# Two cross-attention layers: earlier first pairs, staged keys, and other banks in the first and last steps

## The chip, the cores and the metric

One core of a Trainium2 chip runs the whole program. The metric is the device time of one execution in microseconds. Before the change it was 1169.17 us, the median of three runs (1168.26 to 1172.04).

## The reference, cut to what matters

Two cross-attention layers follow each other. The input x has 2 batches of 2048 rows of 512 channels, the context 2 batches of 128 rows of 1024 channels; there are 16 heads of 64.

```python
q = x @ Wq;  k = ctx @ Wk;  v = ctx @ Wv              # 16 heads of 64
logits = einsum('bhqd,bhkd->bhqk', q, k) * 0.125
logits = logits + col_bias                            # -20 * (1 - mask) in the columns of two token sets
probs = softmax(logits, axis=-1)
out = einsum('bhqk,bhkd->bhqd', probs, v) @ Wo + bo
x = out + x                                           # then the same again with the second layer's weights
```

## The kernel before, in words

Each float32 matrix is split into a high and a low part (the rounded value and the rest), and each projection is three matmuls: high by high, low by high, high by low. ScalarE (ACT) makes the high parts, VectorE (DVE) the low ones.

**The stage of keys and values.** The loop at L434 to L467 runs over 2 layers of 16 weight tiles of 512 KB: tiles 0 to 7 of a layer are for the keys (24 matmuls of 256 columns each, PSUM banks 0 to 3), tiles 8 to 15 for the values (12 matmuls of 512 columns, banks 4 to 7). The list TILES (L184) sets the order of all loads and splits and puts the four tiles of the first layer's Wq among them, after every tile n with n % 8 == 5. Four staging buffers and four slots for the split parts stand between the loads and TensorE (PE): a tile is split only when PE is done with the tile four before it in its layer's order (L612), and a load is issued only when the split of four tiles before is done (L234). At tile 9 of each layer ACT and DVE evict the keys, as high and low parts (L618, L808), into qb and qa; SyncE (SP) stores them to DRAM at tiles 12 and 14 (L316). Keys and values of one batch are loaded back later by load_k and load_v. The values leave PSUM after tile 15, for the first layer at tile 1 of the next (L629, L798). The first 512 columns of x are loaded at list position 12 (L304).

Since the keys pass through qa and qb, nothing may write these before the key stores have landed: ACT and DVE wait for that ahead of the first query (L627, L796), and GpSimd (POOL) ahead of its two fills (L909).

**The steps.** The second part goes through 16 chunks of 512 columns (8 in each layer) with 8 pairs of heads each, so 128 pairs k. `STEPS` runs from -2 to 137, and every engine has its own in-order program of it. On PE, step k does: logits_a(k+1), logits_b(k), probs_v(k-1), each fourth step denominators, the first half of an output unit, turn_maxima(k+1), the second half, project_q(k+3). Pair k moves as follows: project_q (L431, 12 matmuls) fills the query bank; ACT's q_hi (L595) and DVE's q_lo (L765) evict it into qa and qb; SP copies 32 rows within qa and from qa to qb (dup_q, L350 and L352); logits_a (L484) gives logits; DVE takes maxima of blocks (L822); PE turns them (L507) into an idle logits bank; DVE reduces and negates (L830); SP copies the row into qb (max_row, L359); logits_b (L497) adds the low parts and the negated maxima; ACT takes the exponential (L652); probs_v (L517) multiplies by the values. ACT and POOL fold the probabilities (L663, L923); every fourth step PE sums them into denominators (L526), DVE takes reciprocals (L848), SP spreads them (L372), DVE multiplies (L841, six steps after the pair began); o_high (L677) and o_low (L930) split the result for the output projection (L535), which is done in units u = k - 10 of 12 matmuls, one output tile and one half of the contraction each. add_out (L850) adds each unit into res with the bias or the earlier half; store_y stores.

Query pairs use bank 0 alone (only pair 1 uses bank 1), so project_q(k) waits for the eviction of pair k - 1 (L422). Output units use bank 1 alone before the last chunk; in the last chunk they take six banks in turn. The last four units (u from 124) are done at once in the last step, with the contraction outside and the tiles inside. The residual of each chunk is loaded into res, which is free only once the chunk before it is stored. In steps 2 to 9 the eight slices of Wo are split (L687, L867), and at step 5 the next chunk of x (L602, L758).

Of the kernel before, what the change touches and what calls it, by code (L numbers as in the profile page):

```python
# [12 lines left out]
P = 128  # L13
# [4 lines left out]
def two_cross_attentions(nc, xT, ctxT, masks, Wk, Wv, Wq0, Wq1, Wo, bo, idx, yT):  # L18
# [30 lines left out]
    kh_d = nc.dram_tensor("kh_d", (LAYERS * B, P, PAIRS * T), F32, kind="Internal").ap()  # L49
    kl_d = nc.dram_tensor("kl_d", (LAYERS * B, P, PAIRS * T), F32, kind="Internal").ap()  # L50
# [5 lines left out]
    with ExitStack() as ctx:  # L56
# [45 lines left out]
        k_hi = qb[:, :, :, :].rearrange("p a b n -> p (a b n)")  # L102
        k_lo = qa[:, :, :, :].rearrange("p a b n -> p (a b n)")
# [62 lines left out]
        bcl_in = [sem(f"bcl_in{i}") for i in range(4)]  # L166
# [15 lines left out]
        K_STORES = 2 * B  # L182
# [48 lines left out]
        def _(sp):  # L231
# [30 lines left out]
            def load_k(c, half):  # L262
                lb = c // CPB
                heads = slice(half * 8, half * 8 + 8)
                ms = slice(half * 4 * T, (half + 1) * 4 * T)

                need(sp, lg_done, 2 * (PAIRS * (c - 1) + 4 * half + 4))
                sp.dma_start(ka[EXT:P, heads, :].bitcast(F32),
                             ext_d[c // NCH, :, :].unsqueeze(1).to_broadcast([R, 8, T])).then_inc(ka_in[half], 16)
                for dst, k_d, at, rows, done in ((ka, kh_d, 0, slice(0, D), ka_in), (ka, kl_d, D, slice(0, HALF), ka_in),  # L270
                                                 (kb, kh_d, 0, slice(0, D), kb_in), (kb, kl_d, D, slice(HALF, D), kb_in)):
                    n = rows.stop - rows.start
                    to = dst[at:at + n, heads, :].rearrange("d (m h) t -> d h m t", h=2).bitcast(F32)
                    for h in range(2):
                        sp.dma_start(to[:, h, :, :], k_d[lb, h * D + rows.start:h * D + rows.stop, ms]  # L275
                                     .rearrange("d (m t) -> d m t", t=T)).then_inc(done[half], 16)

            def load_v(c, half):
                need(sp, pv_done, PAIRS * (c - 1) + 4 * half + 4)
                cs = slice(half * 512, (half + 1) * 512)  # L280
                sp.dma_start(v[:, cs], v_d[c // CPB, :, cs]).then_inc(v_in[half], 16)

            def load_res(c, t):

                need(sp, y_out[t], 16 * c)
                src, col = x_source(c)
                sp.dma_start(res[:, t, :], src[t * P:(t + 1) * P, col:col + Q]).then_inc(r_in[t], 16)

            def store_y(u):
# [4 lines left out]
                sp.dma_start(dst[t * P:(t + 1) * P, col:col + Q], res[:, t, :]).then_inc(y_out[t], 16)  # L294

            def load_slice(n):

                need(sp, sl_lo, n - WBUF + 1)
                sp.dma_start(w_st[:, n % WBUF, :, :], slice_source(n)).then_inc(sl_in[n % WBUF], 16)

            for n in range(4, len(TILES)):
                w_load(n)
                l, w = TILES[n]
                if n == 12:  # L304
# [11 lines left out]
                if l is not None and w in (W_TILES - 4, W_TILES - 2):  # L316

                    part, dst, split = (k_hi, kh_d, k_hi_done) if w == W_TILES - 4 else (k_lo, kl_d, k_lo_done)
                    sp.wait_ge(split, 4 * (l + 1))
                    for b in range(B):  # L320
                        sp.dma_start(dst[l * B + b, :, :].rearrange("p (m t) -> p m t", t=T),
                                     part.rearrange("p (m b t) -> p m b t", b=B, t=T)[:, :, b, :].bitcast(F32))\
                          .then_inc(k_out, 16)
                if l == 1 and w == 3:

                    sp.wait_ge(k_out, 16 * K_STORES)
                    sp.wait_ge(ext_out, 16 * LAYERS)
                    sp.wait_ge(pool_c, 8)
                    load_k(0, 0)
                if l == 1 and w == 5:  # L330

                    sp.wait_ge(v_out, 16 * B)
                    load_v(0, 0)
            load_k(0, 1)
            load_v(0, 1)
            sp.wait_ge(sup_out, 16 * 4)
            sp.wait_ge(pool_c, POOL_CONSTS)
            for buf in range(2):
                load_sup(0, buf)

            sp.wait_ge(k_out, 16 * K_STORES * LAYERS)
            sp.wait_ge(v_out, 16 * B * LAYERS)
            sp.wait_ge(w_lo_done, len(TILES))
# [18 lines left out]
            def spread(k):  # L362
# [3 lines left out]
                if k >= LAST - 4:  # L366
                    sp.wait_ge(x_lo_done, XT * TOTAL)
                    dst, done = x_f[:, i, :], bcl_in[i]
# [5 lines left out]

            for k in STEPS:
# [30 lines left out]
                if PAIRS <= k < LAST + PAIRS and s < XT:  # L406
                    load_res(c - 1, s)
            store_y(LAST - 1)
# [5 lines left out]
        def _(pe):  # L414
            def project_q(k):
# [17 lines left out]

            for l in range(LAYERS):  # L434
                for w in range(W_TILES):
                    n, kk, sl = l * W_TILES + w, w % KTL, w % 4
                    if n == KV - 1:


                        pe.wait_ge(k_lo_done, 4 * LAYERS)  # L440
                        pe.wait_ge(w_lo_done, len(TILES) - 1)
                        project_q(0)
# [25 lines left out]

            pe.wait_ge(consts, DVE_CONSTS)
            pe.wait_ge(pool_c, POOL_CONSTS)  # L470

            def logits_a(k):
                c, i, buf = k // PAIRS, k % PAIRS, k % 2
                if c % CPB == 0 and i % 4 == 0:
                    pe.wait_ge(ka_in[i // 4], 16 * 5 * (c // CPB + 1))
                if i < 2:
                    pe.wait_ge(sup_in[buf], 16 * (c + 1))

                pe.wait_ge(dupa_in[buf], 16 * (k // 2 + 1))
                need(pe, p_done, 2 * (k - 2) + 2)  # L480
                need(pe, mrow_done, k)
                for h in range(2):
                    pe.wait_ge(qhi_done, 2 * k + h + 1)
                    pe.matmul(lg_ps[buf][h][:, :], ka[:, 2 * i + h, :], qa[:, buf, h, :], start=True, stop=False,  # L484
                              skip_group_check=True).then_inc(lga_done, 1)

            def logits_b(k):
                c, i, buf = k // PAIRS, k % PAIRS, k % 2
                if c % CPB == 0 and i % 4 == 0:
                    pe.wait_ge(kb_in[i // 4], 16 * 4 * (c // CPB + 1))  # L490

                pe.wait_ge(dupb_in[buf], 16 * (k // 2 + 1))
                pe.wait_ge(mrow_in[buf], 16 * (k // 2 + 1))
                pe.wait_ge(mred_done, 2 * k + 2)
                for h in range(2):
                    pe.wait_ge(qlo_done, 2 * k + h + 1)
                    pe.matmul(lg_ps[buf][h][:, :], kb[:, 2 * i + h, :], qb[:, buf, h, :], start=False, stop=True,  # L497
                              skip_group_check=True).then_inc(lg_done, 1)

            def turn_maxima(k):  # L500
                free = lg_ps[(k + 1) % 2][0]
                if k == 0:
                    pe.wait_ge(v_done, 4 * LAYERS)

                need(pe, p_done, 2 * (k - 1) + 1)
                pe.wait_ge(mred_done, 2 * k + 2)
                pe.transpose(free[0:32, 0:P], mred[:, k % 2, :], ident[:, :]).then_inc(mt_done, 1)  # L507

            def probs_v(k):
                c, i = k // PAIRS, k % PAIRS  # L510
                if c % CPB == 0 and i % 4 == 0:
                    pe.wait_ge(v_in[i // 4], 16 * (c // CPB + 1))
                pe.wait_ge(p_done, 2 * k + 2)
                need(pe, oun_done, k)
                for h in range(2):
                    hd = 2 * i + h
                    mm = pe.matmul(pv_ps[h * D:(h + 1) * D, :], v[:, hd * D:(hd + 1) * D], probs[:, k % 2, h, :],  # L517
                                   start=True, stop=True)
                mm.then_inc(pv_done, 1)

            def denominators(n):

                pe.wait_ge(fold_done, 8 * n + 8)
                need(pe, rec_done, n)
                for j in range(4):
                    mm = pe.matmul(sum_ps[32 * j:32 * j + 32, :], ssel[:, :], fold[:, j, :], start=True, stop=True)  # L526
                mm.then_inc(sum_done, 1)

            def project_out(u, tiles, kks):
                c, hf = u // PAIRS, u % PAIRS // 4  # L530
                for kk in kks:
                    pe.wait_ge(o_done, PAIRS * c + 4 * hf + kk + 1)
                    for t in tiles:
                        for n, (wt, oo) in enumerate(((wo_hi, o_hi), (wo_lo, o_hi), (wo_hi, o_lo))):
# [436 lines left out]
```

## Time and profile before

| what | value |
|---|---|
| median of three runs | 1169.17 us |
| the profiled execution's own time | 1173.99 us |
| its span, first to last instruction | 1172.2 us |
| mean granted TensorE clock | 0.993 |
| PE busy / weight loads | 96% / 67% |
| DVE, ACT, POOL busy | 68%, 58%, 48% |
| DMA, mean over the span | 138 GB/s |

Busy times are shares of the span. Matmuls overlap, so that a matmul which is listed with 0.39 us may have its successor start after 0.23. Idle time stands in square brackets, with what ended it.

### The profile page before, as it was taken

To read this page: it belongs to the slowest core of one execution; us is meant where nothing else is said; L and a number is where in the kernel's file an instruction comes from. 1 tells how busy PE (TensorE), PEld (TensorE's weight loads), DVE (VectorE), ACT (ScalarE), POOL (GpSimd) and SP (SyncE) were. 2 spreads that over 40 slices of the span, in tenths; PEclk is the share of its full clock that TensorE was granted. 3 is DMA by queue.
4 is the path that set the end of the run, shared out by engine and by line. 5 is a ranking of instruction groups with operands and counts; after the bars stand their busy time and mean duration, and the time that the engine had idled before them with its cause. 6 is when DMAs were issued, how large, how long until landed. Compare 5 with 4: busy or idle time off the path is not lost.

```text
span 1172.2 us, 16954 instructions
## 1 busy us (share of the span) xinstructions
PE 1127.7 (96%) x5056; PEld 783.6 (67%) x5056; DVE 794.3 (68%) x1098; ACT 680.7 (58%) x1166; POOL 558.9 (48%) x400
## 2 busy tenths in 40 slices
PE   6997888999999999999999999999999999999988
PEld 6896545666666666766666666676666666666656
DVE  7563487767676567777786777767676766667763
ACT  4452585656555565656665666656565656656551
POOL 1001354555555454555655465555454554555562
PEclk9998899999999999999999999999999999999999
DMA  8887355354454536364655656363556445463534
GB/s 257 289 280 210 91 119 132 78 154 92 126 148 117 162 83 163 74 155 108 180 146 140 171 122 156 74 162 82 145 124 174 102 115 132 98 145 82 121 72 134
DMA packets 100776, 161.65 MB, mean 138 GB/s; under 512 B 18384, under 2 KB 42064, under 8 KB 100688
## 3 DMA queue, kind: packets, MB, share of 16 engines
q1 hardware_dynamic: 99712, 158.42, 52.9%
q10 hardware_dynamic: 912, 2.12, 0.5%
q8 instruction: 43, 0.70, 0.2%
q14 instruction: 45, 0.37, 0.1%
q0 software_dynamic: 64, 0.03, 0.0%
HBM read 69.75 MB, written 23.13 MB: 79 GB/s over the span
## 4 chain that ended last, share of the span: by engine, by line
PE 89%; DMA 4%; DVE 3%; SPq 2%; issue 2%; POOL 1%; ACT 1%; DVEq 0%; ACTq 0%; POOLq 0%
PE bank L535 30%; PE bank L431 29%; PE bank L517 9%; PE bank L484 5%; PE bank L497 5%; PE bank L454 4%; PE bank L526 3%; PE bank L464 2%; DMA qa<-qa 2%; SPq L275 1%; PE bank L507 1%; DVE qb L765 1%; DMA res<-Wv 1%; DVE mred L822 1%; DMA res<-Wk 1%
## 5 line engine op out<-in xcount | busy, mean ns | idle before, releaser
L923 POOL TENSOR_TENSOR fold<-fold,probs 64x512 f32<-64x512 f32 x256 | 378.9, 1480 | 476.6 <-ACT fold L663 457.6
L822 DVE TRANSPOSE_TENSOR_REDUCE mred<-bank 128x16 f32<-128x512 f32 x256 | 167.8, 693 | 164.1 <-PE bank L484 163.0
L595 ACT CAST qa<-bank 64x512 fp32r<-64x512 f32 x256 | 148.7, 581 | 223.9 <-PE bank L431 220.7
L535 PE MATMUL bank<-o_hi,wo_hi 128*128 128x512 f32 x512 | 224.0, 438 | 3.4 <-DVE res L861 1.9
L535 PE MATMUL bank<-o_lo,wo_hi 128*128 128x512 f32 x512 | 201.5, 393 | 0.0
L535 PE MATMUL bank<-o_hi,wo_lo 128*128 128x512 f32 x512 | 200.4, 391 | 0.0
L930 POOL TENSOR_TENSOR o_lo<-o_f,o_hi 128x512 fp32r<-128x512 f32 x128 | 170.8, 1335 | 34.0 <-ACT o_hi L677 16.1
L535 PEld LDWEIGHTS bank<-o_hi,wo_hi 128*128 128x128 f32 x512 | 96.0, 187 | 129.0 <-issue 73.8
L765 DVE TENSOR_TENSOR qb<-bank,qa 64x512 fp32r<-64x512 f32 x256 | 171.2, 669 | 6.9 <-ACT qa L595 3.0
L677 ACT CAST o_hi<-o_f 128x512 fp32r<-128x512 f32 x128 | 79.5, 621 | 159.8 <-DVE o_f L841 159.4
L663 ACT COPY fold<-probs 64x512 f32<-64x512 f32 x256 | 158.5, 619 | 11.3 <-PE bank L526 5.8
L431 PE MATMUL bank<-x_hi,wq_hi 128*128 128x512 f32 x512 | 141.9, 399 | 7.7 <-DVE qb L765 7.7
L652 ACT ACTIVATE probs<-bank 128x512 f32<-128x512 f32 x256 | 138.9, 595 | 10.6 <-PE bank L497 7.2
L431 PE MATMUL bank<-x_hi,wq_lo 128*128 128x512 f32 x512 | 139.4, 395 | 0.0
L517 PE MATMUL bank<-probs,v 128*64 128x512 f32 x512 | 138.1, 618 | 0.0
L431 PE MATMUL bank<-x_lo,wq_hi 128*128 128x512 f32 x512 | 137.9, 391 | 0.0
L841 DVE TENSOR_TENSOR o_f<-o_f,bc 128x512 f32<-128x512 f32 x124 | 129.2, 1042 | 0.0
L848 DVE RECIPROCAL rec<-bank 128x512 f32<-128x512 f32 x32 | 107.4, 3357 | 21.9 <-DMA bc<-rec 21.2
L431 PEld LDWEIGHTS bank<-x_hi,wq_hi 128*128 128x128 f32 x512 | 96.5, 190 | 30.4 <-issue 9.2
L431 PEld LDWEIGHTS bank<-x_hi,wq_lo 128*128 128x128 f32 x512 | 97.8, 191 | 21.5
L535 PEld LDWEIGHTS bank<-o_lo,wo_hi 128*128 128x128 f32 x512 | 96.1, 188 | 22.5
L431 PEld LDWEIGHTS bank<-x_lo,wq_hi 128*128 128x128 f32 x512 | 97.0, 190 | 20.8 <-DVE x_lo L758 0.3
(82 smaller groups left out, 1198.9 us busy)
## 6 DMA issues: line engine op xcount, KB each, us to landing
bc<-rec SPq DMA_DIRECT2D x124, 256.0 KB, 3.6
qa<-qa SPq DMA_DIRECT2D x128, 128.0 KB, 2.2
qb<-qa SPq DMA_DIRECT2D x128, 128.0 KB, 2.3
x_f<-xT SPq DMA_DIRECT2D x32, 256.0 KB, 3.3
res<-xT SPq DMA_DIRECT2D x32, 256.0 KB, 3.6
x_d<-res SPq DMA_DIRECT2D x32, 256.0 KB, 3.4
x_f<-x_d SPq DMA_DIRECT2D x32, 256.0 KB, 3.3
res<-x_d SPq DMA_DIRECT2D x32, 256.0 KB, 3.4
```

The costliest lines, as they stand in the source:

```text
L431: mm = pe.matmul(q_bank(k)[:, :], wt[:, i, t, :], xx[:, t, :], start=(n == 0), stop=(n == 3 * XT - 1))
L517: mm = pe.matmul(pv_ps[h * D:(h + 1) * D, :], v[:, hd * D:(hd + 1) * D], probs[:, k % 2, h, :], start=True, stop=True)
L535: mm = pe.matmul(out_bank(u + t)[:, :], wt[:, hf, u % 4 + t, kk, :], oo[:, 4 * hf + kk, :], start=(kk == 0 and n == 0), stop=(kk == 3 and ...
L595: nc.scalar.copy(qa[0:D, buf, h, :], q_bank(k)[h * D:(h + 1) * D, :]).then_inc(qhi_done, 1)
L652: nc.scalar.activation(probs[:, k % 2, h, :], lg_ps[k % 2][h][:, :], ACT.Exp).then_inc(p_done, 1)
L663: nc.scalar.copy(fold[h * D:(h + 1) * D, k % 4, :], probs[(1 - h) * D:(2 - h) * D, k % 2, h, :])\
L765: nc.vector.tensor_tensor(qb[0:D, buf, h, :], q_bank(k)[h * D:(h + 1) * D, :], qa[0:D, buf, h, :], ALU.subtract).then_inc(qlo_done, 1)
L822: nc.vector.tensor_reduce(mred[:, buf, 16 * h:16 * h + 16], lg_ps[buf][h][:, :].rearrange("p (b q) -> p b q", q=32), AX_X, ALU.max, apply_ ...
L841: nc.vector.tensor_tensor(o_f[:, k % OBUF, :], o_f[:, k % OBUF, :], by, ALU.mult).then_inc(on_done, 1)
L848: nc.vector.reciprocal(rec[:, :], sum_ps[:, :]).then_inc(rec_done, 1)
L923: nc.gpsimd.tensor_tensor(fold[at, k % 4, :], fold[at, k % 4, :], probs[at, k % 2, h, :], ALU.add).then_inc(fold_done, 1)
L930: nc.gpsimd.tensor_tensor(o_lo[:, i, :], o_f[:, k % OBUF, :], o_hi[:, i, :], ALU.subtract).then_inc(o_done, 1)
```

## The change

- Keys are evicted two tiles later (tile 11 of each layer) and into own buffers: the high parts into the three buffers of w_st and one of o_f, the low parts into probs. They are stored in four pieces of 256 KB each, at tiles 14 and 15, in another order in DRAM. qa and qb are free from the start, so POOL fills them at the start.
- The first two query pairs are projected after tiles 11 and 12 of the second layer's value tiles, logits_a(0) follows tile 13, turn_maxima(0) tile 14 and project_q(2) the last one; the steps then begin at 0. project_q(0) waits for all 36 tiles to be split.
- Up to pair 12, queries use banks 0 and 1 in turn and wait for the eviction of pair k - 2. From unit 118 on, output units use banks 1, 0, 2, 3, 4, 5 in turn.
- Wq tiles follow tiles 9, 13, 17 and 21; x is loaded at position 20 of the list; load_k and load_v of the first chunk's second half come at tiles 9 and 11 of the second layer; the first layer's values are evicted at tile 3.
- The last chunk's residual is loaded into x_f at step 120. The last four units are done one after another, each with its contraction inside. The last two reciprocal spreads go to fold.

```diff
-        k_hi = qb[:, :, :, :].rearrange("p a b n -> p (a b n)")
-        k_lo = qa[:, :, :, :].rearrange("p a b n -> p (a b n)")
+        k_hi = [w_st[:, m, :, :].rearrange("p a n -> p (a n)") for m in range(WBUF)] + [o_f[:, 5, :]]
+        k_lo = [probs[:, m // 2, m % 2, :] for m in range(4)]
...
-            if n % 8 == 5:
-                TILES.append((None, n // 8))
+            if n in (9, 13, 17, 21):
+                TILES.append((None, (n - 9) // 4))
...
-        STEPS = range(1 - AHEAD, LAST + UNIT)
+        STEPS = range(LAST + UNIT)
+        ALT = UNIT + AHEAD - 1
         def q_bank(k):
-            return out_ps if k == 1 else q_ps
+            return out_ps if k % 2 and k < ALT else q_ps
+        def turn_bank(k):
+            return q_ps if k == 0 else lg_ps[(k + 1) % 2][0]
+        ROUND = LAST - UNIT
         def out_bank(u):
-            if u // PAIRS < TOTAL - 1:
-                return out_ps
-            return (out_ps, q_ps, banks[2], banks[3], banks[4], banks[5])[u % PAIRS % 6]
+            return out_ps if u < ROUND else banks[(1, 0, 2, 3, 4, 5)[(u - ROUND) % 6]]
+        def res_tile(u):
+            c, t = u // PAIRS, u % 4
+            return x_f[:, t, :] if c == TOTAL - 1 else res[:, t, :]
...
-                if n == 12:
+                if n == 20:
                     sp.wait_ge(c_lo_done, 4)
                     for t in range(XT):
                         load_x(0, t)
...
+                if k == LAST - PAIRS:
+                    for t in range(XT):
+                        load_res(TOTAL - 1, t)
...
-                if k == 1:
+                if k < 2:
                     pe.wait_ge(k_lo_done, 4 * LAYERS)
-                else:
-                    need(pe, qhi_done, 2 * (k if k != 2 else 1))
-                    need(pe, qlo_done, 2 * (k if k != 2 else 1))
+                if k == 0:
+                    pe.wait_ge(w_lo_done, len(TILES))
+                if k == 2:
+                    pe.wait_ge(mrow_done, 1)
+                before = k - 2 if k <= ALT else k - 1
+                need(pe, qhi_done, 2 * before + 2)
+                need(pe, qlo_done, 2 * before + 2)
...
+                    if l == 1 and w == KTL + 3:
+                        project_q(0)
+                    if l == 1 and w == KTL + 4:
+                        project_q(1)
+                    if l == 1 and w == KTL + 5:
+                        pe.wait_ge(consts, DVE_CONSTS)
+                        pe.wait_ge(pool_c, POOL_CONSTS)
+                        logits_a(0)
+                    if l == 1 and w == KTL + 6:
+                        turn_maxima(0)
+            project_q(2)
...
-                whole = u >= 0 and u < LAST - 4
-                if whole:
+                if u >= 0:
                     before_out(u)
-                    project_out(u, [0], [0, 1])
+                    project_out(u, (0, 1))
                 if ok(k + 1):
                     turn_maxima(k + 1)
-                if whole:
-                    project_out(u, [0], [2, 3])
-                if u == LAST - 4:
-                    before_out(u)
-                    project_out(u, range(4), range(4))
+                if u >= 0:
+                    project_out(u, (2, 3))
...
-                if l is not None and w == KTL + 1:
+                if l is not None and w == KTL + 3:
                     act.wait_ge(w_used, l * W_TILES + KTL)
                     if l:
                         act.wait_ge(k_out, 16 * K_STORES * l)
                     for m in range(4):
-                        nc.scalar.mul(k_hi[:, m * 512:(m + 1) * 512], banks[m][:, :], SCALE).then_inc(k_hi_done, 1)
+                        nc.scalar.mul(k_hi[m].bitcast(F32R), banks[m][:, :], SCALE).then_inc(k_hi_done, 1)
...
-                    act.wait_ge(k_out, 16 * K_STORES * LAYERS)
                     q_hi(0)
+                    q_hi(1)
...
-                if k >= LAST - 4:
-                    dve.wait_ge(bcl_in[k % 4], 16)
-                    by = x_f[:, k % 4, :]
+                if k >= LAST - 2:
+                    dve.wait_ge(bcl_in[k % 2], 16)
+                    by = fold[:, k % 2, :]
```

## Rows read from the trace of the kernel before

**Rows 1.** Page, busy us (share of the span) x instructions
```profile
PE 1127.7 (96%) x5056; PEld 783.6 (67%) x5056; DVE 794.3 (68%) x1098; ACT 680.7 (58%) x1166; POOL 558.9 (48%) x400
```
**Rows 2.** Busy time by stretch: us, each engine (instructions), granted clock, DMA share, GB/s
```profile
81.47:114.08 32.61, 27.39 (x122) 22.38 (x121) 13.46 (x15) 12.50 (x17) 3.62 (x2) 0.96 0.71 210
114.08:131.33 17.25, 14.37 (x41) 9.62 (x41) 7.28 (x13) 5.30 (x10) 2.54 (x2) 0.68 0.23 61
131.33:185.06 53.73, 43.78 (x187) 25.81 (x185) 40.02 (x57) 41.81 (x74) 28.84 (x20) 1.00 0.51 125
185.06:194.30 9.24, 8.22 (x27) 5.46 (x28) 5.90 (x9) 4.40 (x8) 2.53 (x2) 0.82 0.38 102
194.30:1138.93 944.63, 934.89 (x4087) 631.32 (x4085) 660.57 (x917) 573.72 (x1007) 507.38 (x354) 1.00 0.52 126
```
**Rows 3.** Timeline of PE: start us, us, line, tile, count [idle before, releaser]
```profile
103.25 0.39 PE L464 MATMUL bank<-o_hi,wo_hi 128*128 128x512 f32 x1
...
105.97 1.07 PE L431 MATMUL bank<-x_hi,wq_hi 128*128 128x512 f32 x4
...
114.08 1.19 PE L484 MATMUL bank<-qa,ka 128*128 128x512 f32 x2 [5.22 <-DMA qa<-qa]
...
116.47 2.04 PE L431 MATMUL bank<-x_hi,wq_hi 128*128 128x512 f32 x4
...
131.32 0.28 PE L507 MATMUL bank<-ident,mred 128*32 128x128 f32 x1
```
**Rows 4.** Timeline of ACT and DVE: the split of the last value tile
```profile
98.90 1.05 ACT L613 CAST o_hi<-o_f 128x1024 fp32r<-128x1024 f32 x1 [3.68 <-DMA o_f<-Wv]
...
99.98 1.23 DVE L777 TENSOR_TENSOR o_lo<-o_f,o_hi 128x1024 fp32r<-128x1024 f32 x1 [3.51 <-ACT o_hi L613]
```
**Rows 5.** Timeline of one step in order: PE, ACT, DVE
```profile
137.41 0.28 PE L507 MATMUL bank<-ident,mred 128*32 128x128 f32 x1
...
138.60 1.17 PE L431 MATMUL bank<-x_hi,wq_hi 128*128 128x512 f32 x4 [0.90 <-DVE qb L765]
...
141.44 0.62 PE L484 MATMUL bank<-qa,ka 128*128 128x512 f32 x2
141.64 1.19 ACT L595 CAST qa<-bank 64x512 fp32r<-64x512 f32 x2 [1.38 <-PE bank L431]
...
141.94 1.31 DVE L822 TRANSPOSE_TENSOR_REDUCE mred<-bank 128x16 f32<-128x512 f32 x2 [0.95 <-PE bank L484]
...
143.50 0.28 PE L507 MATMUL bank<-ident,mred 128*32 128x128 f32 x1
```
**Rows 6.** Page, DMA issues: KB each, us from issue to landing
```profile
qa<-qa SPq DMA_DIRECT2D x128, 128.0 KB, 2.2
```
**Rows 7.** Timeline of DVE: the second reciprocal
```profile
179.78 3.36 DVE L848 RECIPROCAL rec<-bank 128x512 f32<-128x512 f32 x1 [1.80 <-DMA bc<-rec]
```
**Rows 8.** Timeline of PE behind it
```profile
185.05 0.27 PE L507 MATMUL bank<-ident,mred 128*32 128x128 f32 x1 [2.95 <-DVE mred L822]
186.34 1.97 PE L431 MATMUL bank<-x_hi,wq_hi 128*128 128x512 f32 x4 [1.02 <-DVE qb L765]
```
**Rows 9.** Busy time by stretch, columns as in rows 2: the key and value stage
```profile
35.00:40.00 5.00, 5.00 (x26) 4.23 (x26) 3.62 (x6) 4.25 (x7) 0.00 (x0) 1.00 0.25 82
...
45.00:80.00 35.00, 34.37 (x236) 31.73 (x235) 21.80 (x21) 18.80 (x21) 0.00 (x0) 1.00 0.99 332
```
**Rows 10.** Timeline of PE at the end
```profile
1143.02 0.50 PE L535 MATMUL bank<-o_hi,wo_hi 128*128 128x512 f32 x1 [1.08 <-DVE res L861]
...
1146.84 0.50 PE L535 MATMUL bank<-o_hi,wo_hi 128*128 128x512 f32 x1 [0.78 <-DVE res L861]
...
1168.52 0.39 PE L535 MATMUL bank<-o_lo,wo_hi 128*128 128x512 f32 x1
```
**Rows 11.** Timeline of DVE at the end: the last chunk's first add
```profile
1153.24 0.75 DVE L856 SCALAR_TENSOR_TENSOR res<-bank,bo_s,res 128x512 f32<-128x512 f32 x1 [5.86 <-DMA res<-x_d]
```
**Rows 12.** Timeline of POOL at the end: the last o_low
```profile
1160.63 1.29 POOL L930 TENSOR_TENSOR o_lo<-o_f,o_hi 128x512 fp32r<-128x512 f32 x1 [1.34 <-ACT o_hi L677]
```

More of the change, by code:

```diff
@@ L165, in two_cross_attentions @@
         bc_in = [sem(f"bc_in{i}") for i in range(2)]
-        bcl_in = [sem(f"bcl_in{i}") for i in range(4)]
+        bcl_in = [sem(f"bcl_in{i}") for i in range(2)]
         on_done = sem("on_done")
@@ L315, in _ @@
                                          part[a * MR // 2:(a + 1) * MR // 2, :].bitcast(F32)).then_inc(sup_out, 16)
[L316 to L322, printed above, removed]
+                if l is not None and w in (W_TILES - 2, W_TILES - 1):
+                    part, dst, split = (k_hi, kh_d, k_hi_done) if w == W_TILES - 2 else (k_lo, kl_d, k_lo_done)
+                    for m in range(4):
+                        sp.wait_ge(split, 4 * l + m + 1)
+                        sp.dma_start(dst[l, :, 2 * m:2 * m + 2, :, :].rearrange("p m b t -> p (m b t)"), part[m])\
                           .then_inc(k_out, 16)
                 if l == 1 and w == 3:
-                    sp.wait_ge(k_out, 16 * K_STORES)
                     sp.wait_ge(ext_out, 16 * LAYERS)
-                    sp.wait_ge(pool_c, 8)
+                    sp.wait_ge(pool_c, POOL_CONSTS)
                     load_k(0, 0)
-                if l == 1 and w == 5:
-                    sp.wait_ge(v_out, 16 * B)
+                if l == 1 and w == 6:
                     load_v(0, 0)
[L334 to L343, printed above, removed]
+                    sp.wait_ge(sup_out, 16 * 4)
+                    for buf in range(2):
+                        load_sup(0, buf)
+                if l == 1 and w == 9:
+                    load_k(0, 1)
+                if l == 1 and w == 11:
+                    load_v(0, 1)
             def dup_q(k):
@@ L432, in project_q, with logits_a @@
                 mm.then_inc(q_done, 1)
+            def logits_a(k):
+                c, i, buf = k // PAIRS, k % PAIRS, k % 2
+                if c % CPB == 0 and i % 4 == 0:
+                    pe.wait_ge(ka_in[i // 4], 16 * 5 * (c // CPB + 1))
+                if i < 2:
+                    pe.wait_ge(sup_in[buf], 16 * (c + 1))
+                pe.wait_ge(dupa_in[buf], 16 * (k // 2 + 1))
+                need(pe, p_done, 2 * (k - 2) + 2)
+                need(pe, mrow_done, k)
+                if k == 1:
+                    pe.wait_ge(v_done, 4 * LAYERS)
+                for h in range(2):
+                    pe.wait_ge(qhi_done, 2 * k + h + 1)
+                    pe.matmul(lg_ps[buf][h][:, :], ka[:, 2 * i + h, :], qa[:, buf, h, :], start=True, stop=False,
+                              skip_group_check=True).then_inc(lga_done, 1)
@@ new lines, in logits_b @@
+            def logits_b(k):
+                c, i, buf = k // PAIRS, k % PAIRS, k % 2
+                if c % CPB == 0 and i % 4 == 0:
+                    pe.wait_ge(kb_in[i // 4], 16 * 4 * (c // CPB + 1))
+                pe.wait_ge(dupb_in[buf], 16 * (k // 2 + 1))
+                pe.wait_ge(mrow_in[buf], 16 * (k // 2 + 1))
+                pe.wait_ge(mred_done, 2 * k + 2)
+                for h in range(2):
+                    pe.wait_ge(qlo_done, 2 * k + h + 1)
+                    pe.matmul(lg_ps[buf][h][:, :], kb[:, 2 * i + h, :], qb[:, buf, h, :], start=False, stop=True,
+                              skip_group_check=True).then_inc(lg_done, 1)
@@ new lines, in turn_maxima, with probs_v @@
+            def turn_maxima(k):
+                if k == 0:
+                    pe.wait_ge(qhi_done, 2)
+                    pe.wait_ge(qlo_done, 2)
+                need(pe, p_done, 2 * (k - 1) + 1)
+                pe.wait_ge(mred_done, 2 * k + 2)
+                pe.transpose(turn_bank(k)[0:32, 0:P], mred[:, k % 2, :], ident[:, :]).then_inc(mt_done, 1)
+            def probs_v(k):
+                c, i = k // PAIRS, k % PAIRS
+                if c % CPB == 0 and i % 4 == 0:
+                    pe.wait_ge(v_in[i // 4], 16 * (c // CPB + 1))
+                pe.wait_ge(p_done, 2 * k + 2)
+                need(pe, oun_done, k)
+                for h in range(2):
+                    hd = 2 * i + h
+                    mm = pe.matmul(pv_ps[h * D:(h + 1) * D, :], v[:, hd * D:(hd + 1) * D], probs[:, k % 2, h, :],
+                                   start=True, stop=True)
+                mm.then_inc(pv_done, 1)
@@ new lines, in denominators, with project_out @@
+            def denominators(n):
+                pe.wait_ge(fold_done, 8 * n + 8)
+                need(pe, rec_done, n)
+                for j in range(4):
+                    mm = pe.matmul(sum_ps[32 * j:32 * j + 32, :], ssel[:, :], fold[:, j, :], start=True, stop=True)
+                mm.then_inc(sum_done, 1)
+            def project_out(u, kks):
+                c, hf, t = u // PAIRS, u % PAIRS // 4, u % 4
+                for kk in kks:
+                    if t == 0 or c == TOTAL - 1:
+                        pe.wait_ge(o_done, PAIRS * c + 4 * hf + kk + 1)
+                    for n, (wt, oo) in enumerate(((wo_hi, o_hi), (wo_lo, o_hi), (wo_hi, o_lo))):
+                        mm = pe.matmul(out_bank(u)[:, :], wt[:, hf, t, kk, :], oo[:, 4 * hf + kk, :],
+                                       start=(kk == 0 and n == 0), stop=(kk == 3 and n == 2))
+                if kks[-1] == 3:
+                    mm.then_inc(out_done, 1)
@@ L467, in _ @@
                     mm.then_inc(w_used, 1)
[L469 to L534, printed above, removed]
-                            mm = pe.matmul(out_bank(u + t)[:, :], wt[:, hf, u % 4 + t, kk, :], oo[:, 4 * hf + kk, :],
-                                           start=(kk == 0 and n == 0), stop=(kk == 3 and n == 2))
-                        if kk == 3:
-                            mm.then_inc(out_done, 1)
```

151 lines of the change are left out of this document (84 added, 67 removed).

## The prediction

> **What bounds the kernel now.** I read the page's busy times first: PE is busy for 1127.7 of 1172.2 us [rows 1], so at most 44.5 us of idle time is to be had, and beside it what matmuls lose at half clock. The busy time by stretch says where both are [rows 2]. From 194.3 to 1138.9, nearly all steps, PE idles for 944.6 - 934.9 = 9.7 us at full clock; the code of these steps stays as it is. The rest lies in the first 194 us and in the end: from 81.5 (the second layer's last key tile is done) to 114.1 PE is busy 27.4 of 32.6 us; from 114.1 to 131.3 it idles 2.9 us and the granted clock is 0.68; from 131.3 to 185.1, the steps that have no output unit yet, PE is busy 43.8 of 53.7 us; the stretch after it shows a clock of 0.82. Then I read the timeline of PE in these stretches [rows 3, 5, 8, 10].
>
> **The hand-over from values to steps.** Before, PE does query pair 0 and the last value tile, then pair 1 from 105.97, and then stands for 5.22 us until the copy within qa has landed, since SP waits for the value stores ahead of it. Then logits_a(0), the maxima and pair 2 follow one upon the other, with pairs 2 and 3 mostly at half clock: pair 2's first four matmuls take 2.04 us where they take 1.07 at 105.97 [rows 3]. turn_maxima(2) is at 131.32. I work out the same event for the new order, from 81.47 on. A value tile and a query pair are 12 matmuls of the same size; 105.97 - 103.25 = 2.72 us each [rows 3].
> - Tiles 8 to 11: 4 x 2.72, to 92.4.
> - Added wait: project_q(0) needs all 36 tiles split, and tile 15's slot is that of tile 11, which PE has just left. ACT 1.05, DVE 1.23 [rows 4] and three short hand-overs of 0.03 to 0.05: 2.4 us, to 94.8. Everything on PE is queued behind it; this is a real cost of the change, inside the sum.
> - Pair 0, tile 12, pair 1, tile 13: 4 x 2.72, to 105.7; logits_a(0), two matmuls, 0.5, to 106.2; tile 14 and turn_maxima(0), to 109.0; tile 15 and pair 2, to 114.5. The eviction of pair 0 (1.19 [rows 5]) and the copy (2.2 [rows 6]) lie beside tile 12 and pair 1, and the maxima (1.31 [rows 5]) beside tile 14: the 5.22 us is hidden. If that cover were gone it would be back.
> - logits_a(1), logits_b(0), 1.0, to 115.5; turn_maxima(1) needs the first exponential, which on ACT is behind the eviction of pair 2, 1.2 + 0.6 from 114.5: 116.4, so a wait of 0.9. Pair 3, to 119.3; logits_a(2), to 119.7. logits_b(1) wants the row of maxima: 1.31 of maxima from 115.1, about 1.4 of q_lo (two operations of the size of pair 1's halves), 0.3 of reduction, then 0.1 and a landing as in [rows 6]: 120.3. logits_b(1) and probs_v(0), 1.5: turn_maxima(2) at 121.8.
> That is 131.3 - 121.8 = 9.5 us earlier. The wait for tile 15 has two ends: 2.4, and what its load does (it ended ACT's wait at 98.90 before [rows 4], which would be 98.90 + 2.3 - 94.8 = 6.4 us more). I take 2.4: in the new order only one pair of key stores, 1 MB, is ahead of that load, and the load of keys that stood there is moved ahead by four tiles.
>
> **Two query banks.** In the steps without output, project_q waits for the eviction of the pair before: 0.90 us in the step shown, from 137.41 to 143.50, 6.09 us [rows 5]. Six of the eight steps up to 185.05 have such a wait. With two banks it falls. What is late next? The row of maxima lands about 5.3 us after its logits_a, and its turn on PE comes 5.1 + 0.5 after it: just in time. In one of the six steps (that with the split of x) DVE is the limit and the gain is nothing; nor does it help before 185.05, where reciprocals wait 1.80 us for a spread and take 3.36 [rows 7], and PE 2.95 [rows 8]. So 5 x 0.95 = 4.8 us. Bounds: nothing, if ACT and DVE hold every step; and 53.7 - 43.8 = 9.9 us, at which no wait of PE would be left [rows 2] (ACT with 41.8 and DVE with 40.0 busy are then as full as PE). I take 4.8, since it is read from single waits.
> Behind 185.05 the wait of 1.02 for q_lo falls too [rows 8], and its restart: 1.2 us. The half clock there I leave (2.95 us of idle remains): if it went, 1.7 us more.
>
> **Keys, x and the order of loads.** Key evictions at tile 9 made ACT wait for the last key tile, so no split and no new load: the DMA share is 0.25 from 35 to 40, and 0.99 from 45 to 80, at 332 GB/s [rows 9]. At tile 11 that wait is gone, and the loads run ahead by some 4 us x 0.75 x 0.33 MB = 1.0 MB. Against it, x (1.05 MB), more than one Wq tile (0.52) and the keys and values of the second half (1.2) are moved into the full stretch, 2.8 MB or 8.4 us at 332 GB/s. But loads have up to two and a half tiles of lead when it begins, 6 us, while before they had lost most of it. 1.0 MB is 3 us: 3 + 6 covers 8.4, barely. PE idled in that stretch for 35.00 - 34.37 = 0.63 us [rows 9]. I take it as gone, gain 0.6; the ends are a gain of 0.6 and a loss of 6.
> The stores of keys have the same bytes in pieces of 256 KB, with 2 KB instead of 512 B rows. The full stretch ran at 332 GB/s with no transfer above 512 KB [rows 9]. The Trainium skill says otherwise (DMA: Bandwidth & Descriptors, Measured): one should batch to 1 MiB or more for three quarters of the peak; it has 138 GB/s at 64 KB and 341 at 1 MB. By an estimate between these, some 250 GB/s at 256 KB, a layer's 2.1 MB of stores would take 2 us more, and these would go to the late tiles below.
> POOL's fills, SP's eight store issues instead of four and the waits moved inside load_k lie beside value tiles; four residual loads at step 120 cost SP some 2 us in a step of 7.7, where only copies for the next pair follow: nothing on the path.
>
> **The end.** Unit 119 waits 1.08 us and unit 120 0.78 us for DVE to empty bank 1, behind the reciprocals [rows 10]. With other banks both go. A bracket understates it: a matmul shown with 0.39 overlaps its successor by 0.16, and one after a wait takes 0.34 instead of 0.23 to the next, so 1.86 + 2 x 0.27 = 2.4 us. What is late next: unit 124 needs the last o_low within 2 us of its start, since its contraction is now inside. Before, that ended at 1161.9 [rows 12], because DVE stood 5.86 us for the residual [rows 11]. Now the residual is early, DVE passes add after add as units end, and the last normalise comes behind unit 122's add, at about 1154, with 0.6 and 1.29 more: 1156. Unit 124 starts at 1155.4 and wants it at 1157.5. It holds by 1.5 us. If not, the end is as before. After the last matmul add and store stay, 1172.2 - 1168.9 = 3.3 us.
>
> **Sum.** 0.6 + 9.5 + 4.8 + 1.2 + 2.4 = 18.5 us. The profiled execution, 1173.99 us with a span of 1172.2, comes to 1155.5 and 1153.7. It stands 4.8 us above the median of the runs, so I take the gain from that median: 1169.2 - 18.5 = 1150.7 us.
>
> **Rivals.**
> - *Late tiles.* The loads crowded into the full stretch, or tile 15's behind 1 MB of stores, cost PE what they take: up to 6.4 us as above, and pair 0 at half clock after the longer wait, 12 x 0.2 = 2.4. For it: the share of 0.99 [rows 9]. Against it: the lead. Gain 18.5 - 8.8 = 9.7: 1159.5; with a part of it 1157.
> - *The other engines hold the steps.* Then 4.8 and 1.2 are missing: 1156.7. For it: 41.8 and 40.0 us busy of 53.7 [rows 2]. Against it: PE's waits name q_lo alone.
> - *More than forecast.* The early steps fall near PE's own work and the clock stays full: 5 us more, 1145.7.
> - *It does not begin early.* The copies of pairs 0 and 1 still end late, as SP reaches them only after its last store: everything before 131 stays. Only 8.4 us less the 2.4 of the wait remain at best; with the late tiles too, about 1168, no change. Against it: SP has nothing to do between that store and pair 0.
> - *Slower: the clock.* The wait ahead of pair 0 drops TensorE to 1.2 GHz, and it stays there until turn_maxima(2). Between 94.8 and 121.8 are some 25 us of matmuls, which would take 25 us more: 1169.2 + 6.8 = 1176. It decides from 18.5 us of matmuls at the low level on. For it: after 5.22 us of idle time the clock was 0.68 over 17 us [rows 2, 3], and after 2.95 us the first four matmuls took 1.97 [rows 8]. Against it: in the new order the work behind the wait has no gap, and in [rows 2] the stretch from 185 still has 0.82. The Trainium skill (TensorE: Matmul & The Clock Gate, HAM oscillation) says that repeated waits for DMA keep bringing the clock back down, so a kernel pays again after each; by it this rival is the danger of the new order. The trace agrees in so far as both long waits were followed by half clock [rows 3, 8].
>
> **How the numbers follow.** Forecast 0.62, late tiles 0.17, other engines 0.09, more than forecast 0.05, not early 0.03, slower 0.04. The range takes in the first four with the bounds of the key stage and of the early steps: 1145 to 1159.5. A measurement of this kernel can tell 0.3%, 3.5 us, from no change: faster 0.93, same 0.03, slower 0.04.
>
> **What would show it.** On PE, a wait of about 2.4 us ahead of the first L431 matmul, released by DVE's split; no wait of 5 us behind the last value tile; turn_maxima(2) near 121; steps of 5.1 us instead of 6.1 with no wait for q_lo up to pair 12; still about 3 us before the eleventh; no waits between units 118 and 127; a full clock from 94 to 180. Wrong would be: waits for L777 inside the key stage, tile 15 landing after 93, waits for the last o_low in unit 124, or new waits in the steps up to 1138.

## The result, and the profile after

The changed kernel takes 1164.6 us (median of 14 runs, 1160.7 to 1167.8), the kernel before 1169.4 us (14 runs). The ratio is 0.9947 with a 95% interval from 0.9934 to 0.996: faster by 4.8 us between the medians and by about 6 us by the ratio, where a gain of 18.5 us and 1150.7 us were forecast. The time lies outside the stated range. The profiled execution has a span of 1164.9 us, 7.3 below that of before.

The changed kernel's busy time by stretch shows where the 7.3 us come from. Columns as in [rows 2]; the cuts are the second layer's first key tile (56.35), its last key tile's end (85.71), turn_maxima(2), turn_maxima(10), turn_maxima(11) and unit 118.

```profile
56.35:85.71 29.36, 24.87 (x193) 24.47 (x192) 14.81 (x16) 12.48 (x15) 0.00 (x0) 0.95 0.98 271
85.71:131.11 45.40, 39.17 (x162) 30.54 (x161) 19.62 (x27) 16.74 (x26) 2.57 (x2) 0.92 0.49 163
131.11:180.48 49.37, 43.62 (x187) 25.60 (x185) 39.05 (x57) 41.76 (x74) 29.19 (x20) 1.00 0.57 136
180.48:188.59 8.11, 8.11 (x27) 5.38 (x28) 5.99 (x9) 4.48 (x8) 2.70 (x3) 0.79 0.46 120
188.59:1134.10 945.51, 935.55 (x4087) 632.12 (x4085) 660.35 (x917) 573.52 (x1007) 508.67 (x354) 1.00 0.52 127
```

And before, the row for the second layer's key tiles:

```profile
58.31:81.47 23.16, 23.16 (x194) 23.08 (x193) 14.64 (x15) 12.49 (x15) 0.00 (x0) 1.00 0.97 318
```

| stretch | before, us | after, us | difference | forecast |
|---|---|---|---|---|
| start to the first matmul | 9.9 | 9.1 | -0.7 | 0 |
| first layer's tiles | 48.4 | 47.2 | -1.2 | -0.6 |
| second layer's key tiles | 23.2 | 29.4 | **+6.2** | 0 |
| their end to turn_maxima(2) | 49.9 | 45.4 | **-4.5** | -9.5 |
| to turn_maxima(10) | 53.7 | 49.4 | -4.4 | -4.8 |
| to turn_maxima(11) | 9.2 | 8.1 | -1.1 | -1.2 |
| to turn_maxima(127) | 934.9 | 935.8 | +0.9 | 0 |
| to the last matmul | 39.7 | 37.2 | -2.5 | -2.4 |
| to the end of the span | 3.3 | 3.3 | 0 | 0 |

Four of the forecast gains came out (the first layer's tiles gained 0.6 us more than that). Two entries of the table did not, both before turn_maxima(2), and together they are 11.2 us. The stretch from the last key tile's end to turn_maxima(2) is called the hand-over below. Tile numbers from 16 on count the tiles over both layers, so that 23 is the second layer's last key tile and 24 its first value tile; numbers below 16 are those of the second layer's own count, in which the value tiles are 8 to 15. The two places, in the timeline of PE (start us, us, then in brackets the idle time before and its releaser):

```profile
81.41 0.39 PE L562 MATMUL bank<-wo_hi,o_hi 128*128 128x256 f32 x1 [3.70 <-DVE o_lo L824]
...
102.08 2.05 PE L455 MATMUL bank<-x_hi,wq_hi 128*128 128x512 f32 x4 [5.12 <-issue]
103.93 1.91 PE L455 MATMUL bank<-x_hi,wq_lo 128*128 128x512 f32 x4
105.64 1.52 PE L455 MATMUL bank<-x_lo,wq_hi 128*128 128x512 f32 x4
107.00 0.39 PE L572 MATMUL bank<-o_hi,wo_hi 128*128 128x512 f32 x1
```

The first row is the start of tile 23: PE waited 3.7 us for its split, and ran it in 4.3 us instead of 2.9, since the clock fell to half while it ran. The second is pair 0: it waited 5.1 us, and then its 12 matmuls took 107.00 - 102.08 = 4.9 us instead of 2.7, since the clock had fallen to half. The split of tile 15 is in the timelines of ACT and DVE, and its two times say when pair 0 could start, 100.76 + 1.23 = 101.99:

```profile
99.68 1.04 ACT L643 CAST o_hi<-o_f 128x1024 fp32r<-128x1024 f32 x1 [2.44 <-DMA o_f<-Wv]
```
```profile
100.76 1.23 DVE L824 TENSOR_TENSOR o_lo<-o_f,o_hi 128x1024 fp32r<-128x1024 f32 x1 [2.26 <-ACT o_hi L643]
```

Why tile 23 was late stands in the timeline of SP's queue and in the issue of the value stores on ACT's:

```profile
62.82 0.33 SPq L249 DMA_DIRECT2D o_f<-Wk  x1
72.66 0.33 SPq L294 DMA_DIRECT2D v<-v_d  x1
...
73.76 0.37 SPq L249 DMA_DIRECT2D o_f<-Wk  x1
74.17 0.89 SPq L249 DMA_DIRECT2D res<-Wv  x2
75.11 0.46 SPq L280 DMA_DIRECT2D ka<-ext_d  x1
...
81.21 1.52 SPq L249 DMA_DIRECT2D o_f<-Wv  x2
...
90.26 0.33 SPq L249 DMA_DIRECT2D o_f<-Wv  x1
90.77 1.33 SPq L340 DMA_DIRECT2D kh_d<-w_st  x3
92.23 1.06 SPq L340 DMA_DIRECT2D kh_d<-o_f  x1
93.33 1.01 SPq L249 DMA_DIRECT2D o_f<-Wv  x1
```
```profile
64.02 0.34 ACTq L672 DMA_DIRECT2D v_d<-bc  x1
64.39 0.46 ACTq L672 DMA_DIRECT2D v_d<-fold  x1
```

SP issues nothing from 63.2 to 72.7. It stands in load_v(0, 0), put at tile 6, which waits for the first layer's value stores; these are issued only at 64.0 to 64.9 (the eviction went from tile 1 to tile 3) and land at 72.6. The weight loads are behind it, tile 23's the first of them (73.8). In the kernel before the same stores were issued at 59.8 to 60.7; SP waited 2.3 us for them, issued the same load at 65.7, and a weight load at 66.1.

The rows from 75.11 on bear on pair 0. Tile 15's load is the one at 93.33; it landed 6.3 us later, 2.8 us after PE had left tile 11. Its buffer came free with the split of tile 11, at 91.5, and the high key stores then held its issue back by 1.8 us. Tiles 10 and 11 were themselves late: their loads went out from 81.21 on, behind load_k(0, 1), whose nine loads kept SP busy from 75.1 to 81.2. The change had moved these ahead of them. Tile 10's buffer had been free since 74.5; tile 11's came free only at 81.4, with the split of the late tile 23.

### The profile page after: what moved, and what is told of

It is laid out like the page before. It is cut to its first block, busy times and chain, and to the rows that moved or that the text cites. A ratio compares the mean times of both kernels' runs of the same rounds, so it can differ in the third digit from the quotient of the medians.

```text
span 1164.9 us, 16953 instructions
## 1 busy us (share of the span) xinstructions
PE 1126.1 (97%) x5056; PEld 784.0 (67%) x5056; DVE 793.4 (68%) x1098; ACT 680.6 (58%) x1166; POOL 560.7 (48%) x400
## 4 chain that ended last, share of the span: by engine, by line
PE 89%; DMA 4%; DVE 2%; issue 2%; SPq 1%; ACT 1%; POOL 1%; DVEq 0%; ACTq 0%; POOLq 0%
PE bank L524 31%; PE bank L455 29%; PE bank L506 10%; PE bank L473 5%; PE bank L486 5%; PE bank L515 3%; PE bank L572 3%; PE bank L562 3%; DMA o_f<-Wk 2%; PE bank L496 1%; DMA qa<-qa 1%; SPq L287 1%; DMA v_d<-fold 1%; DVE o_lo L824 0%; DMA res<-Wk 0%
```

## The experiments

The profiles of the eight experiments have their first matmul at 7.5 to 8.1 us, against 9.9 and 9.1 in the two profiles above, though the experiments' edits do not touch what comes before it. So what an edit does is read from the length of its stretch, and not from its position in the span or from a single run's total.

Theory A: two waits in the order of work are all of the loss, SP's for the value stores and TensorE's for all 36 splits. Theory B, the rival *late tiles* of the prediction: too many bytes in the full stretch.

**e1.** The values, and two small loads behind them, are loaded three tiles later.

```diff
-                if l == 1 and w == 6:
+                if l == 1 and w == 9:
+                    load_k(0, 1)
                     load_v(0, 0)
                     sp.wait_ge(sup_out, 16 * 4)
                     for buf in range(2):
                         load_sup(0, buf)
-                if l == 1 and w == 9:
-                    load_k(0, 1)
```

> The changed kernel with one edit on SP's queue: load_v(0,0) and the two load_sup that follow it are issued at tile 9 of the second layer instead of tile 6. Theory A (SP's wait): in the changed kernel SP stands from 63.2 to 72.7 us for the stores of the first layer's values, and the next weight load is queued behind it (73.8), which starves TensorE by 3.9 us in tile 22 and 1.4 us in tile 23. With the edit these two tiles take 2.9 us each, and the second layer's last key tile ends 4 to 5 us earlier (85.7 to about 81). Theory B (the crowded stretch: x, one more Wq tile and the second half's keys are too many bytes): the bytes are the same, so the stalls only move; the last key tile ends within 1.5 us of 85.7.

Measured: one run of 1155.8 us. The second layer's key tiles took 23.9 us instead of 29.4, 5.5 less, with no wait and no half clock at tile 23; 0.6 us of waiting remained ahead of tile 20. (The expectation gives each loss to the tile during which it shows; the 3.9 us lie between tiles 22 and 23, and the 1.4 us of tile 23 are half clock.) The bytes are the same. SP did not stop for the stores of the values:

```profile
61.14 5.60 SPq L249 DMA_DIRECT2D o_f<-Wk  x2
67.67 1.92 SPq L249 DMA_DIRECT2D res<-Wv  x2
...
74.91 0.43 SPq L294 DMA_DIRECT2D v<-v_d  x1
```

Theory A holds for this part: the stall was SP's wait. In the profiles of e2, e7 and e8, which have the changed kernel's order of loads, the key tiles took 28.8, 27.6 and 29.6 us, so e1's 23.9 is clear of what this stretch varies by. The wait ahead of pair 0 stayed (5.7 us, and pair 0 in 5.2 us): it does not come from SP's wait for the values.

**e2.** Pair 0 waits for Wq's last part only.

```diff
                 if k == 0:
-                    pe.wait_ge(w_lo_done, len(TILES))
+                    pe.wait_ge(w_lo_done, TILES.index((None, 3)) + 1)
```

> The changed kernel with one edit: project_q(0) waits for 26 split tiles (the last one of Wq) instead of all 36. In the changed kernel TensorE stands 5.3 us ahead of pair 0, and pair 0 then takes 4.9 us instead of 2.7. Theory A (the wait itself is the loss): tile 11 to pair 1 follow without a gap and at full clock, from the end of tile 11 to pair 2 the work takes 21 us instead of 24.4 + 5.3, gain 7.5 us. Theory B (tile 15 is late anyway, whoever waits): the wait moves to logits_a(0) or to the last value tile, since pair 0's eviction on ScalarE comes behind the split of tile 15; then at least 3 of the 7.5 us come back there.

Measured: one run of 1156.6 us. The hand-over took 37.8 us instead of 45.4: 7.6 us less, all that theory A named. The timeline of PE shows tile 11, pair 0 and tile 12 without a gap and at full clock:

```profile
93.74 0.39 PE L572 MATMUL bank<-o_hi,wo_lo 128*128 128x512 f32 x1
93.97 1.07 PE L455 MATMUL bank<-x_hi,wq_hi 128*128 128x512 f32 x4
94.87 1.07 PE L455 MATMUL bank<-x_hi,wq_lo 128*128 128x512 f32 x4
95.78 1.07 PE L455 MATMUL bank<-x_lo,wq_hi 128*128 128x512 f32 x4
96.69 0.39 PE L572 MATMUL bank<-o_hi,wo_hi 128*128 128x512 f32 x1
```

The late tile 15 cost nothing once pair 0 did not wait for it, for its own matmuls come three tiles and two pairs later. So theory B fell here too.

**e3.** Both edits.

> Both edits in one: values loaded at tile 9, and project_q(0) waiting for 26 splits. Theory A: the gains add, 5 + 7.5 = 12.5 us below the changed kernel, about 1152 us against 1164.6, and 17 below the kernel before: what the prediction had counted. Theory B (bytes and lateness of tile 15): 3 to 6 us below the changed kernel, about 1160.

Measured: 1154.8 us, median of 4 (1149.2 to 1157.5), ratio to the kernel before 0.9885 (0.9853 to 0.9916), nearer to theory A's 1152 than to theory B's 1160. The stretches of its profiled run, the fastest of the four, from the second layer's first key tile to turn_maxima(10):

```profile
54.80:78.00 23.20, 23.20 (x193) 23.03 (x192) 14.43 (x15) 12.31 (x15) 0.00 (x0) 1.00 1.10 311
78.00:116.45 38.45, 36.91 (x163) 28.87 (x161) 19.44 (x27) 16.65 (x26) 2.57 (x2) 1.00 0.62 207
116.45:166.00 49.55, 43.66 (x187) 25.63 (x185) 39.04 (x57) 41.82 (x74) 29.36 (x20) 1.00 0.56 136
```

Key tiles are back at 23.2 us, with no idle time; the hand-over is 38.5, and the clock 1.00 in all three stretches. In these stretches the two gains add: 6.2 + 6.9 = 13.1 us against the changed kernel. The median shows 9.8 of it; the four runs are spread over 8 us. The mean granted clock goes with the time (0.999 at 1149.2 us, 0.997 at 1152.9, 0.995 at 1156.6 and 1157.5), but only the fastest run has a profile, so where the others lost their time is not shown.

**e4.** The changed kernel with x loaded early, `if n == 12:` instead of `if n == 20:`.

> The changed kernel with x loaded at list position 12 again instead of 20, so that 1 MB less goes through the crowded stretch. Theory B (crowding) expects the stalls of tiles 19, 22 and 23 (0.9, 3.9 and 1.4 us) to shrink by 3 us in all. Theory A (SP's wait for the value stores) expects less than 1.5 us, because the wait ends with the value stores and these are issued after the eviction at tile 3 in either order.

Measured: one run of 1162.3 us; the second layer's key tiles took 26.0 us instead of 29.4, 3.4 less, as theory B said and not theory A. Against the four profiles with the changed kernel's loads (27.6 to 29.6 us) it is 1.6 to 3.6 us less, so the size is uncertain. The waits ahead of tiles 22 and 23 were 0.7 and 2.1 us, with no half clock, and the half clock alone had cost 1.4 us in the changed kernel. But SP's queue shows that the wait is still there, from 61.2 to 69.8:

```profile
59.42 1.76 SPq L249 DMA_DIRECT2D o_f<-Wk  x1
69.80 0.33 SPq L294 DMA_DIRECT2D v<-v_d  x1
```

Counted from the first key tile's start, the value stores were issued at 6.0 us instead of 7.7 and SP was released at 15.8 instead of 16.3; in e2, e7 and e8 the stores came at 7.3 to 8.1 and the release at 16.0 to 17.4. So the megabyte counts: without it the stores and, by less, the release come earlier. Theory A was too narrow. Which part of the 1.6 to 3.6 us came through SP's wait is not shown; without that wait the megabyte was worth at most 0.9 us (key tiles of 23.9 in e1 and 23.2 in e3, 23.0 in e5 below).

**e5.** e3 with x early.

> Both edits (values loaded at tile 9, pair 0 waiting for 26 splits) and x loaded at list position 12 as before the change. The two edits together gave 1154.8 with no stall of note left in the key and value stage. Theory A (waits in SP's and TensorE's order are all of the loss): x early brings less than 1 us more, about 1154. Theory B (bytes in the crowded stretch cost on their own): 1 to 3 us more, about 1152, and the 0.5 us stall in tile 25 goes.

Measured: 1151.2 us, median of 4 (1150.5 to 1151.9), against 1170.3 for the kernel before on the same chip, ratio 0.9842 (0.9828 to 0.9857). Key tiles 23.0 us, hand-over 38.2, and the 0.5 us stall at tile 25 is gone. Within the profile x early is worth only 0.2 + 0.3 us more; the 3.6 us between the medians of e3 and e5 are less than the spread of e3, so how much of it is x stays open. This version beats both kernels, with a gain of 19 us. That this is the gain that the prediction expected is in part chance: the forecast had the wait of 2.4 us in its sum, which e5 does not have, and without it would have been 20.9 us.

**e6.** The kernel before with two query banks up to pair 12, and the wait for the last of these pairs ahead of the first output unit, which uses the same bank.

```diff
         def q_bank(k):
-            return out_ps if k == 1 else q_ps
+            return out_ps if k % 2 and k < ALT else q_ps
...
-                    need(pe, qhi_done, 2 * (k if k != 2 else 1))
-                    need(pe, qlo_done, 2 * (k if k != 2 else 1))
+                    before = k - 2 if k <= ALT else k - 1
+                    need(pe, qhi_done, 2 * before + 2)
+                    need(pe, qlo_done, 2 * before + 2)
```

> The kernel before with one part of the change: queries up to pair 12 use banks 0 and 1 in turn and wait for pair k - 2. By the prediction's step from turn_maxima(2) to turn_maxima(10) is 53.7 - 4.8 = 48.9 us and to turn_maxima(11) 1.2 us less than 9.2; with pairs 1 to 3 freed as well, 1 to 2 us more. In all 6 to 8 us below the kernel before, about 1162. The rival (ScalarE and VectorE hold the steps): under 2 us.

Measured: 1161.5 us, median of 4, ratio 0.993 (0.9911 to 0.9946), so 8.7 us below the kernel before. Busy time by stretch, from turn_maxima(2) to turn_maxima(10) and on to turn_maxima(11):

```profile
126.10:175.60 49.50, 43.61 (x186) 25.58 (x185) 39.04 (x57) 41.81 (x74) 29.26 (x20) 1.00 0.54 136
175.60:183.70 8.10, 8.07 (x27) 5.49 (x28) 5.95 (x9) 4.41 (x8) 2.59 (x3) 0.79 0.43 117
```

49.5 and 8.1 us, as in the changed kernel (49.4 and 8.1); the rival that other engines hold the steps has fallen. The hand-over took 46.7 us instead of 49.9, since from turn_maxima(1) to turn_maxima(2) it is 5.0 us instead of 7.6. The three differences, 3.2 + 4.2 + 1.1 = 8.5 us, are the gain of 8.7. By the medians this one edit alone gives more than the whole change did (8.7 against 4.8 us; the intervals of the two ratios overlap). Against e5's hand-over of 38.2 us, the early first pairs are worth 8.5 us when they do not wait.

**e7.** The changed kernel with units 118 and 119 on bank 1, `ROUND = LAST - PAIRS`.

> The changed kernel with units 118 and 119 on bank 1 again, so that only the last chunk takes banks in turn. The prediction puts the whole gain of the end on these two: waits of 1.1 and 0.8 us for the adds return and the stretch from the last turn_maxima to the last matmul is 39.6 us again instead of 37.2. The rival (the gain came from the last four units or from the early residual) expects it to stay within 0.7 us of 37.2.

Measured: one run of 1166.1 us; from turn_maxima(127) to the last matmul 39.7 us again, and the two waits are back, in the numbers of [rows 10]:

```profile
1135.12 0.50 PE L524 MATMUL bank<-o_hi,wo_hi 128*128 128x512 f32 x1 [1.08 <-DVE res L896]
...
1138.93 0.50 PE L524 MATMUL bank<-o_hi,wo_hi 128*128 128x512 f32 x1 [0.78 <-DVE res L896]
```

The end's gain is these two waits; the rival (the last four units or the early residual) has fallen.

**e8.** The changed kernel with the last weight load ahead of the second layer's stores of high key parts, which are issued at tile 15 with the low ones.

```diff
-                    part, dst, split = (k_hi, kh_d, k_hi_done) if w == W_TILES - 2 else (k_lo, kl_d, k_lo_done)
+                    parts = ((k_hi, kh_d, k_hi_done), (k_lo, kl_d, k_lo_done))
+                    if l:
+                        parts = () if w == W_TILES - 2 else parts
+                    else:
+                        parts = parts[:1] if w == W_TILES - 2 else parts[1:]
+                    for part, dst, split in parts:
```

> The changed kernel with the second layer's stores of high key parts issued at tile 15, behind the last weight load, instead of at tile 14 ahead of it. The prediction's 2.4 us for the wait ahead of pair 0 took tile 15 as landed. Theory A (the last load was late behind 1 MB of key stores): the wait, 5.3 us in the changed kernel, shrinks to 2.4 to 3, and pair 0 may keep full clock (2.7 instead of 4.9 us). The rival (the load is late for the time at which its buffer came free, or the split is): it stays above 4.5 us.

Measured: one run of 1162.2 us. The wait ahead of pair 0 was 3.7 us instead of 5.3, and pair 0 took 4.1 us instead of 4.9. Neither expectation was met: the megabyte of stores accounts for 1.6 us. ACT's cast of tile 15 still waited for its load:

```profile
95.85 1.04 ACT L648 CAST o_hi<-o_f 128x1024 fp32r<-128x1024 f32 x1 [1.79 <-DMA o_f<-Wv]
```

The rest over 2.4 us is that load: it was issued at 89.98, as soon as the split of tile 11 had ended (89.96). The loads of tiles 10 and 11 had gone out at 79.65, behind load_k(0, 1) (73.9 to 79.6); tile 10's buffer had been free since 73.4, tile 11's since 79.2. SP's wait for the values, which had delayed tile 23, is not needed for it: in e1, without that wait, the wait ahead of pair 0 was 5.7 us, with tiles 10 and 11 again behind load_k(0, 1) (69.6 to 74.9). What load_k(0, 1) costs there is not shown, since no run has it in another place.

## Why the prediction was wrong, point by point

- **The step that failed first: "Keys, x and the order of loads".** It counted bytes against a rate and a lead, and took the stretch as just covered. It did not ask what is queued behind load_v(0, 0) on SP. The eviction of the values was moved two tiles later and the load one tile, so SP reached the wait 0.9 us before the stores were even issued: 9.5 us without an issue, and 5.5 us lost on PE (e1). The lead that I counted on, 6 us, could not cover a stop of 9.5 us. The bytes alone left 0.6 us (e1), so "barely covered" was right for them. The rate of 332 GB/s for all of them was too high: the key tiles of e3 and before show 311 and 318, and it does not hold for the loads of keys (last section). What the key stores in pieces of 256 KB cost by themselves no run separates.
- **The term that was mis-sized: the wait ahead of pair 0.** The place and its mechanism were foreseen. Its lower end was taken, 2.4 us; it measured 5.3, and 2.2 more for pair 0 at half clock, so 7.5 in place of 2.4. The argument for the lower end was that the load of keys, moved ahead by four tiles, no longer stood before tile 15's. It overlooked that this load then stood before those of tiles 10 and 11, whose splits free the buffers of tiles 14 and 15 (its share is open), and it gave nothing for the high key stores between tile 14's load and tile 15's (1.6 us by e8). e2 shows that pair 0 needs no split behind the last one of Wq.
- **Right: the copies and value stores are hidden.** The 5.22 us of [rows 3] is gone in every version with the early pairs. turn_maxima(1) waited 1.1 us for the exponential (0.9 forecast), and without the two waits the stretch is 38.2 to 38.5 us (40.3 forecast, with the 2.4 of the wait).
- **Right: two query banks.** 4.4 and 1.1 us against 4.8 and 1.2; e6 has them alone. The wait ahead of the eleventh turn and its half clock remained as forecast, 2.74 us and a clock of 0.79.
- **Right: the end.** 2.5 us against 2.4 (e7). Unit 124 kept its place: the last o_low ended at 1151.8, 0.8 us before it was wanted (1.5 forecast).
- **The steps from 188 to 1134 did not change** (945.5 us; 944.6 before).
- The rival *late tiles* named 1157 to 1159.5, and the kernel came in at 1164.6. It took the two places as one (up to 6.4 us for either, and 2.4 for the clock at pair 0, 8.8 in all), where both happened: 6.2 at the key tiles, 2.9 and 2.2 at pair 0, 11.3 us. The upper end of the range was worked out with this 8.8, and so too low.
- *Slower: the clock.* Pair 0 ran at half clock after 5.1 us of idle time, but the full clock was back at its end: the value tile behind it took 2.7 us. The trace agrees with the Trainium skill (TensorE: Matmul & The Clock Gate, HAM oscillation) in that each long wait for a transfer brings the clock down again: it was paid at tile 23 (1.4 us) and at pair 0 (2.2 us), but not over 18 us of matmuls.

## What to carry to other kernels

When a producer (here an eviction and its store) and a consumer on an in-order queue (the load back) are moved together, compute the distance between them anew: the consumer's wait holds everything queued behind it, here the weight loads. A wait for "everything is split" in the middle of a pipeline costs the lateness of its last part, plus the clock after it; wait for what the matmul reads. And test the parts of a bundle one by one: here one of them alone gave 8.7 us, the bundle 5 to 6, the bundle with two waits mended 14 (with runs spread over 8 us), and with x early as well 19.

## What the runs showed of the hardware that was not expected

- The fall of the clock does not always come with the wait. In the changed kernel pair 0's first matmul after 5.1 us was slow already; tile 23, after 3.7 us, ran 1.2 us at full clock (0.12 us from one matmul to the next) and then 3.1 us at half (0.21); in e8, also after 3.7 us, pair 0's first five matmuls were 0.23 us apart and the last six 0.43; at the key tiles of e8 the clock was low from the first matmul after 2.6 us of idle time. Single waits of 0.9 us, one per step, left it at 1.00 (before, 131 to 185 us, [rows 2, 5]).
- The stores of the values, 1 MB in all, held SP until 72.7, 8.3 us after the second one's issue, when the share of the DMA engines was 1.15 (60 to 65 us) and 1.02 (65 to 70). The same store took 5.5 us in the kernel before (issued at 60.2, share 1.10), 10.2 in e5 (60.4) and 3.6 at 107.9 in the kernel before, where little else ran. So one store of 512 KB landed after 3.6 to 10.2 us.
- The DMA engines can be as busy and move little more than half: in the changed kernel 233 GB/s from 60 to 65 us at a share of 1.15, and 409 GB/s from 65 to 70 at 1.02. In the first, 1091 of 1252 packets were under 2 KB, in the second 57 of 553; the loads of keys, issued from 54.8 to 59.7, are in the first. By an estimate from this, the 0.9 MB of keys' loads moved into the full stretch cost 3.9 us of the DMA engines' time at 233 GB/s, not 2.8 at 332.
